# Attention pipeline of a two-layer adaLN kernel: two buffers for the padded values, and the second sequence's scores ahead of the key and query projections

## The chip, the cores and the metric

The kernel runs on one core of one Trainium2 chip. The metric is the device time of one execution in microseconds (us), the median of several runs. The engines are TensorE (PE, with its weight loads as PEld), VectorE (DVE), ScalarE (ACT), GpSimd (POOL) and SyncE (SP).

## The reference

The whole program is two layers of an adaptive-LayerNorm network on x of 16 sequences x 256 positions x 128 features in float32: a retention layer, a mixture of experts by expert choice, a selective-scan layer, and a mixture of experts with two experts per token. The change touches the first of these alone, of which the core is:

```
h = layernorm(x) * (1 + ca) + sa
qT, kT, vT = (h @ Wq.T, h @ Wk.T, h @ Wv.T) in 8 heads of 16
step(S, q, k, v):  S = g * S + k[:, None] * v[None, :];  y = S^T q      (g: one decay for each head)
out = groupnorm(y) over positions and the 16 features of a head, * gn_weight + gn_bias
x = x + ga * (out @ Wo.T)
h2 = layernorm(x) * (1 + cb) + sb;  probs = softmax(h2 @ gate_w)
```

## The kernel before

The program is a row of phases with a barrier between them; `attention_phase` (lines 219 to 730) is the first after the setup. It computes the recurrence in chunks: a sequence of 256 positions is two chunks of 128, scores inside a chunk are masked with the decay, and the state of the first chunk is carried to the second.

The 16 sequences are worked on as 8 pairs, and the pairs pass through a software pipeline of five stages. In round i the engines work on pair i (n0: layer statistics and normalisation), i-1 (n1: transpose, projections), i-2 (n2: scores, masks, results), i-3 (n3: group norm, output, residual, statistics of the new x) and i-4 (n4: second normalisation, router logits, softmax). `rounds` (line 279) writes rounds 0 to 3 and 8 to 11 out, and rounds 4 to 7 as a hardware loop of two turns with two rounds each. A round is called by its i here; TensorE has its first work in round 1.

Nothing but the order in `body` and the semaphores sets the order of work: each engine has its own `body` (DVE line 428, ACT 572, PE 703, POOL 481), goes through it strictly in the order written, and waits on counting semaphores. Within a round TensorE (line 703) does:

1. `turn` (L614): transposes the normalised n1, after ACT's `normalise` of the round before.
2. `states` (L606): the state of the first chunk of n2, after the values' copies.
3. `scores(n2, 0)` (L627): scores of the first sequence of n2. Each sequence has four groups (j) of four products each; a group writes one of three banks, and so the group of index i waits for DVE's mask of index i-3. The first three groups are issued together, the fourth waits for the first mask of its sequence.
4. `group_means` (L636, L637), `turn_again` (L666).
5. `keys_and_queries(n1)` (L643, L646), then `scores(n2, 1)` (L627), then `values(n1)` (L652), which waits until ACT has copied the keys out of the bank that the values write too.
6. `logits(n4)` (L680), after ACT's `second_modulate` (L552); `output(n3)` (L673), after `group_norm` (L540); `first_keys(n1)` (L658), after DVE's decayed queries.
7. `result` for both sequences of n2 (L691, L696): the products of the masked scores with the padded values `vp`.

ScalarE (line 572) does, in this order: `second_norm(n4)` (L500), `modulate(n1)` (L506), `group_rstd(n3)` (L533, L535), `keys_and_queries(n1)` (L514 copies the keys, L517 the queries), `group_norm(n3)` (L540), `layer_rstd(n0)` (L558, L560), `second_modulate(n4)` (L552), `values(n1)` (L522, then L528 into `vp`), `normalise(n0)` (L565), `exponentials(n4)` (L570), `second_rstd(n3)` (L545, L547).

VectorE (line 428) does: group statistics of n3, the state of n2, the masks of the first sequence (L341), `group_variance(n3)` (L361 to L367), `layer_norm(n0)` (L302, L309), `group_affine(n3)` (L373 to L377), the masks of the second sequence, `layer_shift(n0)`, the decayed queries (L321), softmax shift, residual, keys, softmax, second shift.

`vp` holds the values twice with every other head left at zero, so that one product serves two heads at once. It is cleared once, at the phase's start, by DVE. It has one buffer: ACT's `values` waits, for every pair but the first, until the results of the pair before are done (`act.wait_ge(S["y_ps"], n)`, line 525), which come last in TensorE's round.

Of the kernel before, what the change touches and what calls it, by code (L numbers as in the profile page):

```python
# [20 lines left out]
P = 128  # L21
B, L, D = 16, 256, 128
NCH = L // P
# [195 lines left out]
def attention_phase(nc, d, m, ps):  # L219
# [9 lines left out]
    with ExitStack() as ctx:  # L229
        sem = semaphores(nc, ctx)  # L230

        def sb(n, s, dt=F32):
            return ctx.enter_context(nc.sbuf_tensor(n, s, dt))

        Q = 2 * NCH
# [8 lines left out]
        qd = sb("qd", [P, 2, 2, P])  # L244
        kt0 = sb("kt0", [P, 2, D])
        v0 = sb("v0", [P, 2, D])
        vp = sb("vp", [P, 2, Q, D])
        state = sb("state", [P, 2, D])
        prob = sb("prob", [P, 2, 4, 2 * NCH, P])

# [19 lines left out]
        S = {n: sem("a1_" + n) for n in names}  # L270
# [19 lines left out]
        def later(n):  # L290

            return not (isinstance(n, int) and n == 0)
# [198 lines left out]
        def _(act):  # L491
# [4 lines left out]
            def second_norm(n):  # L496
                act.wait_ge(S["x_shift"], n + 1)
                act.wait_ge(S["kept"], n + 1)
                for q in range(Q):
                    act.activation(xb[:, q, :], m.x_res[:, n * Q + q, :], ACT.Identity, bias=xshift[:, q:q + 1],  # L500
                                   scale=xrstd[:, q:q + 1]).then_inc(S["xb"], 1)

            def modulate(n):
                act.wait_ge(S["xT"], n + 1)
                for k in range(2):
                    act.activation(hT[:, k, :], bT[:, k * L:(k + 1) * L], ACT.Identity,  # L506
                                   bias=m.modT[:, 0, 0, bass.ds(2 * n + k, 1)],
                                   scale=m.modT[:, 0, 1, bass.ds(2 * n + k, 1)]).then_inc(S["h"], 1)

            def keys_and_queries(n, w):  # L510
                act.wait_ge(S["k_ps"], n + 1)
                if not (isinstance(n, int) and n < 2):
                    act.wait_ge(S["sc_ps"], 8 * n - 8)
                act.activation(kT[:, w], pairs_of(bP), ACT.Copy).then_inc(S["k_sb"], 1)  # L514
                act.wait_ge(S["q_ps"], n + 1)
                for k in range(2):
                    act.activation(qm[:, w, k], pairs_of(bQ), ACT.Copy, scale=m.const[:, C_PAR + k:C_PAR + k + 1])\  # L517
                        .then_inc(S["qm"], 1)

            def values(n):  # L520
                act.wait_ge(S["v_ps"], n + 1)
                act.activation(v0[:], bP[:, :].rearrange("p (s c d) -> p s c d", s=2, c=NCH)[:, :, 0, :], ACT.Copy)\  # L522
                    .then_inc(S["v_sb"], 1)
                if later(n):
                    act.wait_ge(S["y_ps"], n)
                heads = lambda t: t.rearrange("p (g a d) -> p g a d", a=2, d=DH)
                for k in range(2):
                    act.activation(heads(vp[:, k].rearrange("p q d -> p (q d)"))[:, :, k, :],  # L528
                                   heads(bP[:, :])[:, :, k, :], ACT.Copy).then_inc(S["v_sb"], 1)

            def group_rstd(n):
                act.wait_ge(S["g_var"], n + 1)
                act.activation(glnv[:], gvar[:], ACT.Ln, bias=m.eps[:, 0:1]).then_inc(S["g_ln"], 1)  # L533
                act.wait_ge(S["g_ln"], n + 1)
                act.activation(gr[:], glnv[:], ACT.Exp, scale=-0.5).then_inc(S["g_rs"], 1)  # L535

            def group_norm(n):
                act.wait_ge(S["g_aff"], 2 * n + 2)
                for k in range(2):
                    act.activation(ynT[:, k, :], bY[:, k * L:(k + 1) * L], ACT.Identity, bias=gbi[:, k:k + 1],  # L540
                                   scale=gsc[:, k:k + 1]).then_inc(S["yn"], 1)
# [14 lines left out]
            def layer_rstd(n):  # L556
                act.wait_ge(S["l_mv"], Q * n + Q)
                act.activation(lnv[:], mv[:, :, 1], ACT.Ln, bias=m.eps[:, 0:1]).then_inc(S["l_ln"], 1)  # L558
                act.wait_ge(S["l_ln"], n + 1)
                act.activation(rstd[:], lnv[:], ACT.Exp, scale=-0.5).then_inc(S["l_rs"], 1)  # L560
# [7 lines left out]
            def exponentials(n):  # L568
                act.wait_ge(S["rt_shift"], n + 1)
                act.activation(ex[:], sh[:], ACT.Exp).then_inc(S["rt_exp"], 1)  # L570

            def body(n0, n1, n2, n3, n4, odd):
                if n4 is not None:
                    second_norm(n4)
                if n1 is not None:
                    modulate(n1)
                if n3 is not None:
                    group_rstd(n3)
                if n1 is not None:
                    keys_and_queries(n1, 1 - odd)  # L580
                if n3 is not None:
                    group_norm(n3)
                if n0 is not None:
                    layer_rstd(n0)
                if n4 is not None:
                    second_modulate(n4)
                if n1 is not None:
                    values(n1)
                if n0 is not None:
                    normalise(n0)  # L590
                if n4 is not None:
                    exponentials(n4)
                if n3 is not None:
                    second_rstd(n3)

            rounds(act, body)

        @block.tensor
        def _(pe):
# [40 lines left out]
            def keys_and_queries(n):  # L640
                hf = flat(hT[:])
                pe.wait_ge(S["h"], 2 * n + 2)
                pe.matmul(bP[:, :], m.wk, hf, start=True, stop=True).then_inc(S["k_ps"], 1)  # L643
                if later(n):
                    pe.wait_ge(S["state"], n)
                pe.matmul(bQ[:, :], m.wq, hf, start=True, stop=True).then_inc(S["q_ps"], 1)  # L646

            def values(n):
                hf = flat(hT[:])
                pe.wait_ge(S["k_sb"], n + 1)  # L650
                for q in range(Q):
                    mm = pe.matmul(bP[:, q * D:(q + 1) * D], hf[:, q * P:(q + 1) * P], m.wv, start=True, stop=True)  # L652
                mm.then_inc(S["v_ps"], 1)
# [30 lines left out]
            def result(n, k, w, n3):  # L684
                pe.wait_ge(S["sc_sb"], 8 * n + 4 * k + 4)
                if k == 0:
                    pe.wait_ge(S["state"], n + 1)
                    pe.wait_ge(S["qd"], n + 1)
                    if n3 is not None:
                        pe.wait_ge(S["att"], 2 * n3 + 2)  # L690
                pe.matmul(bY[:, k * L + P:(k + 1) * L], state[:, k, :], qd[:, w, k, :],  # L691
                          start=True, stop=False, skip_group_check=True)
                for c in (1, 0):
                    for j in range(4):
                        for par in range(2):
                            mm = pe.matmul(bY[32 * j:32 * j + 32, k * L + c * P:k * L + (c + 1) * P],  # L696
                                           vp[:, par, k * NCH + c, 32 * j:32 * j + 32],
                                           prob[:, k, j, 2 * c + par, :], start=(c == 0 and par == 0),
                                           stop=(par == 1), skip_group_check=True)
                if k == 1:  # L700
                    mm.then_inc(S["y_ps"], 1)

            def body(n0, n1, n2, n3, n4, odd):
                if n1 is not None:
                    turn(n1)
                if n2 is not None:
                    states(n2)
                if n2 is not None:
                    scores(n2, 0, odd)
                if n3 is not None:  # L710
                    group_means(n3)
                if n4 is not None:
                    turn_again(n4, n1)
                if n1 is not None:
                    keys_and_queries(n1)
                if n2 is not None:
                    scores(n2, 1, odd)
                if n1 is not None:
                    values(n1)
                if n4 is not None:  # L720
                    logits(n4)
                if n3 is not None:
                    output(n3)
                if n1 is not None:
                    first_keys(n1)
                if n2 is not None:
                    result(n2, 0, odd, n3)
                    result(n2, 1, odd, n3)

            rounds(pe, body)  # L730


# [1559 lines left out]
```

## Time and profile before

| | |
|---|---|
| median of 3 runs | 1457.13 us |
| lowest, highest | 1445.59, 1464.18 us |
| the profiled execution's own time | 1469.19 us |
| its span | 1467.0 us |
| mean granted TensorE clock | 0.859 |
| PE busy | 1130.1 us (77%) |
| DVE busy | 893.7 us (61%) |
| ACT busy | 687.8 us (47%) |
| POOL busy | 561.8 us (38%) |

The busy times are sums over the whole program. The span is cut in 40 equal slices of 36.7 us in some lines of the page; a digit there is a share in tenths, 9 for 90% or more. The clock is a share of full speed (2.4 GHz), and its lower level is 0.5 (1.2 GHz). Starts and lengths in the timeline are microseconds from the span's start; what stands in brackets is the engine's idle time just before, and who ended it.

### The profile page before, as it was taken

The numbers are of one execution on the slowest core, as the hardware profiler recorded it, in microseconds if no ns is written. First come the engines' busy times: TensorE is split into PE (matmuls) and PEld (weight loads), VectorE is DVE, ScalarE is ACT, GpSimd is POOL, SyncE is SP. The second block draws the span as 40 slices with busy tenths as digits, with TensorE's granted clock in tenths as the row PEclk, the third lists the DMA queues.
The fourth block names the chain that finished last, engine by engine and source line by source line (L and its number), as shares of the span: only waits on it lengthen the run. The fifth ranks groups of instructions, "written<-read, shape, count | busy, mean of one in ns | idle before, by whom it ended". The sixth has DMA issues, their size and how long they took to land. (4 is left out here: it accounts for less than half of the span.)

```text
span 1467.0 us, 23954 instructions
## 1 busy us (share of the span) xinstructions
PE 1130.1 (77%) x6776; PEld 857.3 (58%) x6777; DVE 893.7 (61%) x1786; ACT 687.8 (47%) x1527; POOL 561.8 (38%) x882
## 2 busy tenths in 40 slices
PE   2887885689978688888888888883374799999860
PEld 1555554334448578777888877773243666666640
DVE  2355553711039599999999999993376633333327
ACT  1334432233324587888778887771241033333320
POOL 1000000300012277777877778770000155555540
PEclk9667775799989789999999999996555599999995
DMA  6000000011010200000000000002310011111115
GB/s 181 0 1 1 0 1 1 0 44 43 29 29 0 58 1 1 1 0 0 0 0 0 0 0 0 0 0 90 97 33 17 6 35 39 36 39 38 38 48 181
DMA packets 41607, 39.87 MB, mean 27 GB/s; under 512 B 4041, under 2 KB 37474, under 8 KB 41202
## 3 DMA queue, kind: packets, MB, share of 16 engines
q1 hardware_dynamic: 32466, 22.37, 5.2%
q0 software_dynamic: 4608, 9.45, 2.3%
q10 hardware_dynamic: 4496, 7.60, 1.5%
q8 instruction: 18, 0.29, 0.1%
q14 instruction: 19, 0.16, 0.0%
HBM read 30.44 MB, written 8.96 MB: 27 GB/s over the span
## 5 line engine op out<-in xcount | busy, mean ns | idle before, releaser
L1181 DVE TENSOR_TENSOR_SCAN s_hs<-s_dA,bank 128x1024 f32<-128x1024 f32 x128 | 291.9, 2280 | 10.2 <-PE bank L1532 10.1
L1409 POOL TENSOR_SCALAR s_dbuT<-s_dtuT,s_BT 128x256 f32<-128x256 f32 x512 | 239.9, 492 | 11.0 <-ACT s_dtuT L1264 8.8
L1292 ACT ACTIVATE s_dA<-s_dt,aneg 128x255 f32<-128x255 f32 x512 | 213.6, 498 | 0.6 <-DVE s_hs L1181 0.4
L1982 POOL DMA_INDIRECT x_xg<-hf_rows,x_src x72 | 69.7, 968 | 236.9 <-issue 170.6
L1532 PE MATMUL bank<-const,s_dbuT 128*128 128x128 f32 x1024 | 139.7, 282 | 26.0 <-POOL s_dbuT L1409 26.0
L1189 DVE TENSOR_TENSOR s_hc<-s_hs,bank 128x1024 f32<-128x1024 f32 x128 | 156.1, 1220 | 5.2 <-PE bank L1520 0.9
L2022 PE MATMUL bank<-w,x_xT 128*128 x288 | 128.4, 569 | 19.0 <-ACT x_xT L2064 16.3
L1550 PE MATMUL bank<-const,s_hc 128*128 128x128 f32 x1024 | 138.0, 280 | 2.2 <-DVE s_hc L1189 2.2
L1532 PEld LDWEIGHTS bank<-const,s_dbuT 128*128 128x128 f32 x1024 | 119.8, 145 | 32.7 <-issue 26.3
L1550 PEld LDWEIGHTS bank<-const,s_hc 128*128 128x128 f32 x1024 | 120.7, 145 | 2.4 <-DVE s_hc L1189 2.4
L2060 ACT ACTIVATE x_a<-bank 128x448 f32<-128x448 f32 x72 | 39.1, 543 | 161.6 <-PE bank L2022 156.7
L484 POOL COPY xn<-xb 128x512 f32 (+1 forms) x8 | 4.9, 612 | 213.3 <-ACT xb L500 213.3
L2022 PEld LDWEIGHTS bank<-w,x_xT 128*128 128x128 f32 x288 | 50.1, 194 | 56.5 <-issue 56.0
L1989 POOL DMA_INDIRECT y_rows<-x_y,x_dst x72 | 71.0, 987 | 29.3 <-issue 22.4
L2044 PE MATMUL bank<-w2d,x_hT 112*128 x576 | 77.8, 278 | 2.6 <-DVE x_y L2092 2.1
L965 POOL COPY yst<-yT 128x512 f32 (+1 forms) x16 | 16.1, 1031 | 166.1 <-POOLq L103 123.2
L920 DVE COPY yT<-bank 128x512 f32 x16 | 11.1, 692 | 110.5 <-PE bank L900 110.5
L2044 PEld LDWEIGHTS bank<-w2d,x_hT 112*128 112x128 f32 x576 | 69.9, 191 | 5.5 <-issue 4.4
L2080 DVE COPY x_src<-from_row 128x1 uint32 (+1 forms) x72 | 11.1, 154 | 100.8 <-PE bank L2031 96.0
L912 ACT ACTIVATE g<-bank 128x512 f32<-128x512 f32 x64 | 38.2, 597 | 58.7 <-PE bank L893 58.7
L893 PE MATMUL bank<-xin,w 128*128 x128 | 59.2, 618 | 5.9 <-DMA w<-in_w 5.9
L1520 PE MATMUL bank<-s_bc,spread 128*128 128x256 bf16 x256 | 50.7, 281 | 16.7 <-DVE s_hc L1189 14.7
(301 smaller groups left out, 2273.6 us busy)
## 6 DMA issues: line engine op xcount, KB each, us to landing
w<-in_w SPq DMA_DIRECT2D x16, 256.0 KB, 3.1
o_yr<-y_rows SPq DMA_DIRECT2D x8, 512.0 KB, 3.9
w<-in_w ACTq DMA_DIRECT2D x1, 3584.0 KB, 13.3
x_res<-in_x SPq DMA_DIRECT2D x4, 512.0 KB
gate<-gates_d SPq DMA_DIRECT2D x2, 1024.0 KB, 5.6
s_gate<-gates_d SPq DMA_DIRECT2D x2, 1024.0 KB, 7.4
hf_rows<-r_rows SPq DMA_DIRECT2D x8, 256.0 KB, 2.2
out<-o_o ACTq DMA_DIRECT2D x8, 256.0 KB, 2.4
```

Source lines behind the costliest of these rows:

```text
L893: pe.matmul(ps[h][:, :], w1[:, k, h * P:(h + 1) * P], m.xin[:, 2 * r + k, a * N:(a + 1) * N], start=True, stop=True).then_inc(hidden[h], 1)
L1181: dve.tensor_tensor_scan(flat(hs[:, j % 2]), flat(dA[:, j % RING]), bDbu[j % 2], 0.0, ALU.mult, ALU.add).then_inc(S["scanned"], 1)
L1189: dve.tensor_tensor(hc[:, j % 2], hs[:, j % 2], bC[:, :].rearrange("p (n t) -> p n t", n=2).unsqueeze(1).broadcast_to([P, NH, 2, L]), ALU. ...
L1292: ins = act.activation(dA[:, j % RING, h, n, 1:], dt[:, k, h, 1:], ACT.Exp, scale=m.aneg[:, h, 2 * j + n:2 * j + n + 1])
L1409: ins = pool.tensor_scalar(dbuT[:, j % RING, c, n, :], dtuT[:, k, c, :], BT[:, k, c, 2 * j + n:2 * j + n + 1], 1.0, ALU.mult, ALU.mult)
L1520: mm = pe.matmul(bC[:, n * L:(n + 1) * L], m.spread[:, 2 * j + n, :], bc[:, k, :], start=True, stop=True)
L1532: mm = pe.transpose(out[:, h, n, c * P:(c + 1) * P], dbuT[:, j % RING, c, n, h * P:(h + 1) * P], ident)
L1550: mm = pe.matmul(part(c, h), hc[:, j % 2, h, n, c * P:(c + 1) * P], ident, is_transpose=True, start=False, stop=(j == SCAN_J - 1 and n == ...
L1982: pool.indirect_dma_start(xg[k][:], None, m.hf_rows[:, :], bass.IndirectOffsetOnAxis(ap=src[k][:, 0:1], axis=0)).then_inc(S["rows"][k], 16)
L1989: pool.indirect_dma_start(m.y_rows[:, :], bass.IndirectOffsetOnAxis(ap=dst[k][:, 0:1], axis=0), y[k][:], None).then_inc(S["sent"][k], 16)
L2022: mm = pe.matmul(ps[2 * k + i][:, 0:I1], xT[:, k, :], m.w13[:, bass.ds(e * 2 + i, 1), :].rearrange("p e i -> p (e i)"), start=True, stop=True)
L2044: mm = pe.matmul(ps[5][:, 0:D], hT[:, k, i, :], m.w2d[:, bass.ds(e * NIC + i, 1), :].rearrange("p e d -> p (e d)"), start=(i == 0), stop=( ...
```

## The change

`vp` gets a second buffer: pairs use the two in turn (w is the parity of the pair's round), and the copy of a pair's values waits for the results of the pair two before it. In TensorE's order, the scores of the second sequence of n2 now come ahead of the key and query projections of n1; the values of n1 follow the projections directly.

```diff
-        vp = sb("vp", [P, 2, Q, D])
+        vp = sb("vp", [P, 2, 2, Q, D])
...
-            def values(n):
+            def values(n, w):
                 act.wait_ge(S["v_ps"], n + 1)
...
-                if later(n):
-                    act.wait_ge(S["y_ps"], n)
+                if not (isinstance(n, int) and n < 2):
+                    act.wait_ge(S["y_ps"], n - 1)
                 heads = lambda t: t.rearrange("p (g a d) -> p g a d", a=2, d=DH)
                 for k in range(2):
-                    act.activation(heads(vp[:, k].rearrange("p q d -> p (q d)"))[:, :, k, :],
+                    act.activation(heads(vp[:, w, k].rearrange("p q d -> p (q d)"))[:, :, k, :],
                                    heads(bP[:, :])[:, :, k, :], ACT.Copy).then_inc(S["v_sb"], 1)
...
-                    values(n1)
+                    values(n1, 1 - odd)
...
-                                           vp[:, par, k * NCH + c, 32 * j:32 * j + 32],
+                                           vp[:, w, par, k * NCH + c, 32 * j:32 * j + 32],
...
                 if n4 is not None:
                     turn_again(n4, n1)
-                if n1 is not None:
-                    keys_and_queries(n1)
                 if n2 is not None:
                     scores(n2, 1, odd)
                 if n1 is not None:
+                    keys_and_queries(n1)
                     values(n1)
```

## Rows read from the trace of the kernel before

**Rows 1.** The page, second part: granted clock of TensorE in 40 slices.

```profile
PEclk9667775799989789999999999996555599999995
```

**Rows 2.** Busy times by round 3 to 8: stretch, length, engines' busy us (count), clock.

```profile
65.09:88.64 23.55, 19.13 (x137) 12.61 (x137) 11.36 (x38) 7.39 (x19) 0.00 (x0) 0.72 0.00 1
88.64:116.36 27.72, 23.59 (x148) 16.85 (x149) 13.12 (x46) 10.17 (x28) 0.61 (x1) 0.62 0.00 1
116.36:141.26 24.90, 20.36 (x149) 14.11 (x149) 13.52 (x49) 10.27 (x28) 0.61 (x1) 0.74 0.01 1
141.26:165.10 23.84, 17.82 (x149) 12.40 (x149) 13.79 (x49) 10.31 (x28) 0.61 (x1) 0.86 0.00 0
165.10:188.68 23.58, 19.26 (x148) 13.89 (x149) 13.34 (x49) 10.18 (x28) 0.61 (x1) 0.78 0.00 0
188.68:211.09 22.41, 19.34 (x148) 13.98 (x149) 12.14 (x40) 8.35 (x23) 0.61 (x1) 0.77 0.00 1
```

**Rows 3.** Timeline, the end of round 6 and the first product of round 7.

```profile
161.59 1.12 PE L696 MATMUL bank<-prob,vp 128*32 128x128 f32 x32
162.78 0.66 ACT L528 ACTIVATE vp<-bank 128x256 f32<-128x256 f32 x2 [5.48 <-PE bank L696]
163.33 1.64 ACT L565 ACTIVATE xn<-x_res,shift,rstd 128x128 f32 x4
165.10 0.65 PE L614 MATMUL bank<-const,xn 128*128 128x128 f32 x4 [2.39 <-ACT xn L565]
```

**Rows 4.** Timeline, the middle of round 7.

```profile
168.31 1.13 PE L627 MATMUL bank<-qm,kT 32*128 32x256 f32 x4 [1.03 <-DVE prob L341]
...
170.08 0.15 DVE L361 COPY gm<-bank 128x4 f32<-128x4 f32 x1
...
170.31 1.79 PE L643 MATMUL bank<-hT,wk 128*128 128x512 f32 x2
...
172.68 0.23 DVE L377 TENSOR_SCALAR gbi<-gbi,gn 128x2 f32<-128x2 f32 x1
173.74 1.18 PE L627 MATMUL bank<-qm,kT 32*128 32x256 f32 x12
...
174.93 2.60 DVE L341 TENSOR_TENSOR prob<-bank,const 128x512 f32<-128x512 f32 x4 [2.03 <-PE bank L627]
175.68 1.12 PE L627 MATMUL bank<-qm,kT 32*128 32x256 f32 x4 [0.77 <-DVE prob L341]
...
176.39 1.02 ACT L552 ACTIVATE h2T<-bank,modT 128x256 f32<-128x256 f32 x2
176.74 1.64 PE L652 MATMUL bank<-wv,hT 128*128 128x128 f32 x8
...
178.16 0.65 PE L680 MATMUL bank<-gate,h2T 128*128 128x8 f32 x3
```

**Rows 5.** Timeline, VectorE at the phase's start.

```profile
23.68 0.91 DVE L296 MEMSET vp<- 128x1024 f32 x1 [4.28 <-PEq L103]
...
28.95 0.87 DVE L302 BATCH_NORM_STATS2 stats<-x_res 128x6 f32<-128x128 f32 x4 [4.36 <-DMA gate<-gates_d]
```

**Rows 6.** Timeline, the middle of round 4.

```profile
93.39 2.07 PE L627 MATMUL bank<-qm,kT 32*128 32x256 f32 x4 [0.76 <-DVE prob L341]
...
96.44 0.16 DVE L361 COPY gm<-bank 128x4 f32<-128x4 f32 x1 [0.25 <-PE bank L637]
97.15 1.91 PE L643 MATMUL bank<-hT,wk 128*128 128x512 f32 x2
99.06 0.23 DVE L377 TENSOR_SCALAR gbi<-gbi,gn 128x2 f32<-128x2 f32 x1
...
100.70 1.84 PE L627 MATMUL bank<-qm,kT 32*128 32x256 f32 x12
...
103.31 0.91 PE L627 MATMUL bank<-qm,kT 32*128 32x256 f32 x3 [0.77 <-DVE prob L341]
103.42 1.02 ACT L552 ACTIVATE h2T<-bank,modT 128x256 f32<-128x256 f32 x2
```

## The prediction

> **What bounds the kernel now.** I read the page's line of TensorE's clock first. The change touches the attention phase alone, which runs from about 30 us to 254 us of a span of 1467.0 us, slices 2 to 7 of 40; there the granted clock moves between 0.6 and 0.9 of full speed [rows 1]. Whatever is won or lost here is a share of some 220 us: 2% of the whole, 29 us, would be 13% of the phase. Next the busy times cut at the first transpose of each round (one pass of TensorE's body, which works on up to five pairs of sequences at different stages). Rounds 3 to 8 take 23.55, 27.72, 24.90, 23.84, 23.58 and 22.41 us; rounds 4 to 7, the full ones, 100.04 together [rows 2]. VectorE and ScalarE are busy little over half of each, TensorE 18 to 24 us of it, so the length is a chain through all three. It also follows the clock: 27.72 us at 0.62, 23.84 us at 0.86 [rows 2].
>
> The chain's links are in the timeline. At a round's end the last value product of TensorE ends at 162.71 (161.59 + 1.12); ScalarE had waited 5.48 us for it before it copies the padded values (0.66), then normalises the next pair (1.64), and TensorE's next transpose starts at 165.10 after 2.39 us idle [rows 3]. Such a pause stands ahead of each of the transposes of rounds 3 to 8, six times. In the middle of a round, the second sequence's scores (173.74) come behind the key and query projections (from 170.31), and VectorE, done with its small work at 172.91, idles 2.03 us until it can mask them [rows 4]. So today the projections cover VectorE's variance, layer statistics and affine, and the scores cover ScalarE's copies of keys and queries.
>
> **The change, part by part.** The second buffer. The values of a pair now wait for the results of two rounds back, which are there. ScalarE can copy and normalise while TensorE makes the results, so the next transpose follows at once. What is late next? After its work for the logits ScalarE needs 0.33 + 0.66 + 1.64 = 2.6 us (the first an estimate, one copy as wide as each of the two that make 0.66); TensorE has logits, output, keys and results ahead, 8.1 us from 178.16 to the round's end at 188.68 less the pause. So all 2.39 us of the pause go, and 0 is the other bound. The larger clear of the buffer doubles 0.91 us on VectorE; that engine then idles 4.36 us for the gates' DMA [rows 5], which hides it. Without this cover it would cost 0.9. No DMA is added or moved.
>
> The scores moved ahead. They start when the fourth mask is there, but the last of its four score groups needs the first mask of its own half, and VectorE takes that only after variance, layer statistics and affine. Now TensorE has nothing to do meanwhile, and behind the waiting group stand both projections, values, logits, output and the second key product. On ScalarE the copy of the keys waits for them, and behind it in order the group norm, the reciprocal root, the second modulation (which the logits need), the values and the normalisation; on VectorE the layer shift waits for ScalarE's root, and behind it the decayed queries.
>
> I compare the links that differ, **at full clock** by round 7 [rows 3, 4]. Leaving: last group of the first half to the key projection, 168.31 to 170.31, 2.00; second scores to their last group, 173.74 to 175.68, 1.94; values to logits, 176.74 to 178.16, 1.42; the pause, 2.39. Sum 7.75. Entering: 168.31 to VectorE's copy of the means at 170.08, 1.77; from there to the end of the affine (172.68 + 0.23), 2.83; first mask to its dependent score group, 174.93 to 175.68, 0.75; and from the end of the query projection (173.74, where the next product starts) to the end of the second modulation (176.39 + 1.02), 3.67, with 0.1 until the logits start. Sum 9.1. The values lie beside that last link. Of the 1.03 us for which the last group of the first half waits on a mask [rows 4] some goes, because VectorE has its softmax of the pair behind it by then: between 0 and 1.03, and I take 0.3, since the group statistics still come first. Net +1.0 us.
>
> **At half clock** by round 4 [rows 6]. Leaving: 93.39 to 97.15, 3.76; 100.70 to 103.31, 2.61; values 1.42 as above, which is short for this clock; the pause 2.39. Sum 10.2. Entering: 93.39 to 96.44, 3.05; to 99.29, 2.85; 0.75; 100.70 to 104.44, 3.74, with 0.1. Sum 10.5. And the last score group now comes ahead of the projections, where the clock was at half, not behind them, where it was full: 2.07 against 1.13 [rows 4, 6], +0.9. Net +1.2. So a full round gets about 1.1 us longer: 4.4 for rounds 4 to 7. Round 3 has no second modulation, its link ends 1.4 us earlier at the group norm: -0.3. Round 8 normalises nothing, so its end holds a smaller pause, which I put at 0.9 in place of 2.39, and VectorE saves the statistics of 0.8: +1.8. Round 2 has neither means nor modulation; bounds -2.4 (the pause alone) and +1.1, I take 0. Sum +5.9.
>
> **The clock** is the unknown price. It went to half (1.2 GHz) by the start of rounds 3 to 5, behind the idle pause, and was full again (2.4 GHz) after a run of products; at half the way from the first transpose (88.64, against 165.10) to the last group is 4.75 us and not 3.21, and the next link 3.05 and not 1.77 [rows 2, 4, 6]: 2.8 us each. The pause goes, so this may come back in three rounds, -8.4; or not, since two new pauses come inside the round (the three free score groups end some 2.4 us before the mask for the fourth, and the values, 1.64 us long, leave 2.1 of the 3.77). I take half, -4.2. Sum of all: +1.7, between -2.5 and +6; a mean clock of the six rounds 0.06 off to either side is, by the 16.2 us per unit worked out below, 6 more: -8 to +12.
>
> The profiled execution took 1469.19 us (span 1467.0), 12 above the median of 1457.13. Added to the median, the forecast is 1459.
>
> **The rivals.** *A gain*: the pause goes and the moved scores cost nothing, because VectorE gets through early and the projections run at full clock. 6 x 2.39 = 14.3: 1443. For it: ScalarE's 5.48 us of waiting, the largest wait in a round [rows 3]. Against: VectorE's 2.03 us of slack [rows 4] is smaller than the 3.4 us of projections that cover it. *Slower by the clock*: the two inner pauses, behind the last score group and ahead of the logits, keep TensorE at half clock through rounds 3 to 8. From 0.62 to 0.86 a round lost 3.88 us, so 16.2 per whole unit; round 4 at 0.50 would be 29.7, new 30.9, four of them 123.5 against 100.04: +23.5. Round 3 (0.72) adds 3.3, round 8 (0.77) 6.2, together 33: 1490. It decides from the point at which the clock is half throughout; at 0.65 in the mean it is only some +12. Against it: with 0.8 of a round busy, full clock was granted again in every round of rows 2. The Trainium skill, "TensorE: Matmul & The Clock Gate", Part 1, says that the throttled state is the default and only activity releases it; by that rule pauses inside the round are what to fear, and the sum would be this rival's. The trace agrees as far as it shows half clock behind its pauses. *The buffer frees nothing*: ScalarE, pushed back by the late projections, still normalises late and the pause stays. Then a round is 1.1 + 2.4 longer, 5 x 3.5: 1475. Against: the 8.1 us of products still ahead.
>
> **How the numbers follow.** Forecast (1451 to 1471 by its bounds; the runs shown spread from 1445.59 to 1464.18) 0.62; gain 0.22; clock 0.09; buffer frees nothing 0.07. The range 1443 to 1475 takes in the gain and the fourth case to about their middles and leaves out the clock. Within 2% (29 us, about what a measurement of this kernel can tell from no change) lies everything but the clock's worst: faster 0.02, same 0.94, slower 0.04.
>
> **What would show it.** In the profile after: no pause between the last value product and the transpose, the values' copies of ScalarE released by the values product and not by the results; VectorE's first mask of the second half with almost no idle time before it, and TensorE waiting some 2.5 us for that mask; TensorE idle 2 to 3 us ahead of the logits, released by the second modulation. Rounds 4 to 7 together 100 to 104 us. It would be wrong if the logits wait under 1 us, if a pause stays ahead of the transpose, or if the mean clock of rounds 3 to 8 moves by more than 0.1.

## The result and the profile after

The changed kernel takes 1465.94 us in the median of 17 runs (1456.98 to 1469.78), the kernel before 1456.57 (1445.59 to 1771.89, 17 runs). The ratio is 1.0065, 95% interval 1.0043 to 1.0087: 9.4 us or 0.65% slower, within 2%, clear of no change. The forecast was 1459 within 1443 to 1475: the direction and the range held, the size did not (9.4 us more, against 2). The profiled execution took 1463.70 us, its span is 1461.5. A few executions run well above the rest of their kernel (before's 1771.89 is one): the medians here and below hold them, the ratios leave them out.

First the granted clock of the changed kernel in 40 slices, the line that answers to [rows 1]. The phase is slices 2 to 7.

```profile
PEclk9777775799989789999999999997555599999995
```

Then its rounds 3 to 8: stretch, length, busy us of PE, PEld, DVE, ACT and POOL, and the clock, against [rows 2].

```profile
62.00:83.29 21.29, 17.67 (x140) 12.04 (x136) 12.60 (x44) 7.53 (x20) 0.00 (x0) 0.76 0.00 1
83.29:109.29 26.00, 20.18 (x152) 14.60 (x149) 13.44 (x49) 10.40 (x28) 0.61 (x1) 0.74 0.00 1
109.29:134.02 24.73, 20.73 (x152) 14.57 (x149) 13.08 (x47) 10.06 (x27) 0.61 (x1) 0.72 0.00 1
134.02:161.41 27.39, 22.32 (x152) 15.71 (x148) 13.84 (x49) 10.20 (x27) 0.61 (x1) 0.69 0.00 0
161.41:187.57 26.16, 20.52 (x152) 14.83 (x148) 13.69 (x51) 10.57 (x28) 0.61 (x1) 0.74 0.00 0
187.57:211.52 23.95, 20.71 (x152) 14.48 (x149) 12.51 (x40) 8.52 (x23) 0.61 (x1) 0.71 0.00 1
```

Rounds 4 to 7 take 104.28 us against 100.04: rounds 3 to 5 got shorter by 2.3, 1.7 and 0.2, rounds 6 and 7 longer by 3.6 and 2.6, round 8 by 1.5. The clock says why it isn't even: round 4 rose from 0.62 to 0.74 and round 6 fell from 0.86 to 0.69.

Now the timeline where round 6 becomes round 7, and ScalarE's copies and normalisation in round 7. It answers to [rows 3].

```profile
160.37 1.12 PE L696 MATMUL bank<-prob,vp 128*32 128x128 f32 x32
161.41 0.66 PE L614 MATMUL bank<-const,xn 128*128 128x128 f32 x4
...
178.88 0.38 ACT L522 ACTIVATE v<-bank 128x256 f32<-128x256 f32 x1
...
179.15 0.67 ACT L528 ACTIVATE vp<-bank 128x256 f32<-128x256 f32 x2
179.68 1.66 ACT L565 ACTIVATE xn<-x_res,shift,rstd 128x128 f32 x4
```

The transpose comes on the heels of the last value product, with no bracket behind it: the pause of 2.39 us is gone. ScalarE copies the values at 179.15, long before the results of 184.58 to 187.57, and waits for nobody.

The middle of round 7 answers to [rows 4].

```profile
164.36 1.12 PE L627 MATMUL bank<-qm,kT 32*128 32x256 f32 x4 [0.76 <-DVE prob L341]
166.13 0.15 DVE L361 COPY gm<-bank 128x4 f32<-128x4 f32 x1
166.44 1.15 PE L627 MATMUL bank<-qm,kT 32*128 32x256 f32 x12
168.72 0.23 DVE L377 TENSOR_SCALAR gbi<-gbi,gn 128x2 f32<-128x2 f32 x1
168.86 1.88 DVE L341 TENSOR_TENSOR prob<-bank,const 128x512 f32<-128x512 f32 x3
169.60 2.07 PE L627 MATMUL bank<-qm,kT 32*128 32x256 f32 x4 [2.00 <-DVE prob L341]
171.60 2.08 PE L643 MATMUL bank<-hT,wk 128*128 128x512 f32 x2
...
177.97 1.02 ACT L552 ACTIVATE h2T<-bank,modT 128x256 f32<-128x256 f32 x2
...
179.04 1.88 PE L680 MATMUL bank<-gate,h2T 128*128 128x8 f32 x8 [2.68 <-ACT h2T L552]
```

Both new waits are there with their releasers: TensorE idles 2.00 us for VectorE's mask, where VectorE had idled 2.03 for TensorE, and 2.68 us for ScalarE's second modulation. The last score group and the key projection behind the first pause, and the logits behind the second, run at half clock (2.07, 2.08 and 1.88 us; the group at full clock is 1.12).

Round 7 is not every round. Ahead of the logits TensorE waits 1.58 to 2.83 us in rounds 4 to 8, but ahead of the last score group it waits 2.0 us only in rounds 4 and 7, and 0.76 to 0.80 in rounds 5, 6 and 8. There the three free groups already run at half clock and take 2.10 us instead of 1.15. Round 5:

```profile
114.58 2.10 PE L627 MATMUL bank<-qm,kT 32*128 32x256 f32 x12
117.47 2.07 PE L627 MATMUL bank<-qm,kT 32*128 32x256 f32 x4 [0.80 <-DVE prob L341]
```

### The profile page after: what moved, and what is told of

Same layout as the page of the kernel before. It is cut to its first block and busy times, and to the rows that moved or that the text cites. A ratio compares the mean times of both kernels' runs of the same rounds, so it can differ in the third digit from the quotient of the medians.

```text
span 1461.5 us, 23954 instructions
## 1 busy us (share of the span) xinstructions
PE 1126.1 (77%) x6776; PEld 856.4 (59%) x6777; DVE 895.0 (61%) x1786; ACT 687.6 (47%) x1527; POOL 561.7 (38%) x882
## 5 line engine op out<-in xcount | busy, mean ns | idle before, releaser
L2021 PE MATMUL bank<-w,x_xT 128*128 x288 | 126.1, 561 | 18.5 <-ACT x_xT L2063 15.3
L627 PE MATMUL bank<-qm,kT 32*128 32x256 f32 x256 | 51.8, 513 | 15.9 <-DVE prob L341 15.8
```

The source lines that it names most:

```text
L627: mm = pe.matmul(bS[i % 3][:, c * 2 * P:(c + 1) * 2 * P].rearrange("p (a t) -> p a t", a=2), kT[rows, w, k, c * P:(c + 1) * P], qm[rows, w ...
L2021: mm = pe.matmul(ps[2 * k + i][:, 0:I1], xT[:, k, :], m.w13[:, bass.ds(e * 2 + i, 1), :].rearrange("p e i -> p (e i)"), start=True, stop=True)
```

## The experiments

A kernel with a part of the change keeps everything else of the kernel before or after, as it says.

**1. The second buffer alone** (the changed kernel with TensorE's old order):

```diff
+                if n1 is not None:
+                    keys_and_queries(n1)
                 if n2 is not None:
                     scores(n2, 1, odd)
                 if n1 is not None:
-                    keys_and_queries(n1)
                     values(n1)
```

> The second buffer alone, TensorE's order as before. Chain theory (each link priced by the engine that sets it): the six pauses of 2.4 us ahead of the transposes go, and 0.9 in round 8; nothing enters. Some 15 us less than the kernel before, ratio about 0.990; if rounds 3 to 5 also start at full clock, up to 23 us less, 0.984. Rival (clock theory: the loss of the changed kernel is a lower mean clock, whatever the order): no clear gain, 0.995 to 1.000. In the trace under the chain theory: values' copies released by the values product, no idle time ahead of the transposes, rounds 4 to 7 together 88 to 92 us.

Measured 1427.64 us, ratio 0.9802 (0.9754 to 0.9851): some 28 us faster, by the medians more than the chain theory's upper end of 23 (0.984, which the interval still takes in), and far from the rival. Its repeat on another chip, told below, gave 0.9814. The two rows are rounds 4 and 5 of its profile, which was the slowest of the six executions (1440.90 us).

```profile
75.11:96.04 20.93, 19.19 (x152) 13.90 (x149) 13.39 (x49) 10.32 (x28) 0.61 (x1) 0.76 0.00 1
96.04:117.04 21.00, 19.28 (x152) 14.45 (x148) 13.09 (x48) 10.23 (x27) 0.61 (x1) 0.76 0.01 2
```

TensorE is busy 19.2 of 21 us: here it is the bound. Six pauses of 2.3 to 2.4 us and one of 0.9 are 15 of the 28 us. The rest is put down to the clock, since rounds 2 to 8 now all begin at full clock; experiment 6 checks it.

**2. The moved scores alone** (the kernel before, with the new order and its one buffer: the diff of experiment 1 the other way round).

> The moved scores alone, with the one buffer of before. Chain theory: the pause of 2.4 us stays and the entering links (VectorE's chain ahead of the masks, ScalarE's chain ahead of the logits) come on top: 5.9 of the prediction's sum plus 14.3 plus 0.9, some 21 us more than before, ratio about 1.014. Rival (the parts don't add: the pause would be hidden by ScalarE's late work in any order): about the changed kernel's 1.0065.

Measured 1482.69 us, ratio 1.0192 (1.0144 to 1.0241): 28 us slower, where the chain theory had 21 (1.014, just outside the interval). The rival is out. The timeline at the end of round 7 has the old pause.

```profile
201.67 0.66 ACT L528 ACTIVATE vp<-bank 128x256 f32<-128x256 f32 x2 [6.97 <-PE bank L696]
...
203.91 0.66 PE L614 MATMUL bank<-const,xn 128*128 128x128 f32 x4 [2.32 <-ACT xn L565]
```

The new ones stand beside it: in rounds 4 to 7 TensorE waits 0.76 to 1.55 us for the last score group's mask and 1.95 to 2.83 us for the second modulation. So the buffer alone gains 28 us, the order alone loses 28, and together they lose 9.4, not 0. Why they don't add is in experiment 6.

**3. ScalarE's second modulation ahead of its key and query copies**, in the changed kernel:

```diff
+                if n4 is not None:
+                    second_modulate(n4)
                 if n1 is not None:
                     keys_and_queries(n1, 1 - odd)
...
                     layer_rstd(n0)
-                if n4 is not None:
-                    second_modulate(n4)
```

> The changed kernel with ScalarE's second modulation moved ahead of its copies of keys and queries. Chain theory: the logits no longer wait for the query copies, the group norm and the root; about 2.1 us less in each of rounds 4 to 8, 10 us less than the changed kernel, ratio to before about 0.999. The output's wait for the group norm comes next, hidden by values and logits within some tenths. Rival (clock theory): below 2 us of change, 1.005 to 1.007.

Measured 1443.29 us, ratio 0.9909 (0.9875 to 0.9944): 22.6 us below the changed kernel, twice the 10 expected. Logits and output in round 5, and that round:

```profile
117.62 0.96 PE L680 MATMUL bank<-gate,h2T 128*128 128x8 f32 x8
...
118.94 1.16 PE L673 MATMUL bank<-wo,ynT 128*128 128x128 f32 x8 [0.35 <-ACT ynT L540]
```

```profile
103.99:124.06 20.07, 16.45 (x153) 11.66 (x149) 13.27 (x49) 10.14 (x27) 0.61 (x1) 0.91 0.01 2
```

The logits wait no more, and the output waits 0.35 us for the group norm, as expected. Rounds 4 to 7 (21.82, 20.07, 22.60, 21.50) sum to 85.99, 4.6 less each, where the pause was 2.2 to 2.8. The rest came with the clock: 0.77, 0.91, 0.77 and 0.76 where it was 0.69 to 0.74. Over rounds 1 to 8 TensorE's busy time fell from 146.24 to 131.14 us for the same work.

**4. VectorE's layer statistics behind the masks**, in the changed kernel:

```diff
-                if n0 is not None:
-                    layer_norm(n0)
                 if n3 is not None:
                     group_affine(n3)
                 if n2 is not None:
                     masks(n2, 1)
+                if n0 is not None:
+                    layer_norm(n0)
```

> The changed kernel with VectorE's layer statistics of n0 moved behind the masks of the second sequence. Chain theory: the mask that the last score group waits for comes 1.3 to 1.4 us earlier in each of rounds 2 to 7, 8 us less than the changed kernel, ratio to before about 1.001; the layer shift waits for ScalarE's root anyway (5.65 us of idle there in the changed kernel). Rival (ScalarE's root chain or the score products at half clock are what the group really waits for): below 2 us of change, 1.005 to 1.007.

Measured 1460.6 us, ratio 1.0039 (1.0012 to 1.0066): some 4 to 5 us below the changed kernel, between the two expectations. The interval meets that of the change, so the gain itself is not clear of the noise, and the profile, the slowest of twelve executions (1469.66 us), cannot show it: its rounds 1 to 8 take 179.78 us against 179.23. Two places of its timeline, rounds 5 and 7, tell why it was at most half:

```profile
113.83 0.23 DVE L377 TENSOR_SCALAR gbi<-gbi,gn 128x2 f32<-128x2 f32 x1
114.73 1.89 DVE L341 TENSOR_TENSOR prob<-bank,const 128x512 f32<-128x512 f32 x3 [0.67 <-PE bank L627]
115.47 2.07 PE L627 MATMUL bank<-qm,kT 32*128 32x256 f32 x4 [0.76 <-DVE prob L341]
...
166.83 2.07 PE L627 MATMUL bank<-qm,kT 32*128 32x256 f32 x4 [1.21 <-DVE prob L341]
```

At 166.83 the wait shrank from 2.00 to 1.21. At 115.47 VectorE was early and itself waited 0.67 us, because the score products ran at half clock (2.10 us for three groups, 1.15 at full): there the products are the bound, and an earlier mask buys nothing. In the changed kernel only rounds 4 and 7 had the long wait for an earlier mask to shorten.

**5. Both of these**, in the changed kernel.

> The changed kernel with the second modulation early on ScalarE and the layer statistics late on VectorE, together. Chain theory: each shortens another pause, so the gains add: the 22 us of the first and 5 us or more of the second below the changed kernel, ratio to before 0.985 or less; with both pauses short TensorE is the bound, and the second buffer in the old order (0.980) may be reached, 0.975 to 0.987. Rival (only one of the two pauses counts, as the chain has room for one): as the early modulation alone, 0.991.

Measured 1429.36 us, ratio 0.9838 (0.9804 to 0.9871). By the ratios that is 33 us below the changed kernel, where the two alone gave 23 and 4: the gains at least add, and the rival (0.991) is out. The new order comes near the old one with the buffer (0.9802), within its interval, but not past it.

**6. The phase by itself.** Four kernels leave out everything after the attention phase: the kernel before, the changed one, the buffer alone and the order alone.

```diff
-    build(nc, d, out)
+    build(nc, d, out, phases=2)
```

> Leaves out everything after the attention phase; the residual is written out instead. The kernel before's order. Its time is set-up, phase and output alone; both theories: some 290 us, the base of the three next to it. It shows how much of the 20 us spread of the whole kernel's runs comes from this phase: under the chain theory with a clock that falls differently in each execution, a spread of 5 us or more.

> The same cut, with the whole change. Chain theory: 9 us more than the cut kernel before, since the whole kernels differ by 9.4 in the median and nothing outside the phase was changed. Rival (part of the 9.4 lies behind the phase, in a clock or an alignment that the phase's end sets): 1 to 4 us more, as the two profiled executions show (179.2 against 178.2 us from round 1 to round 9).

> The same cut, with the second buffer alone. Chain theory with the clock: 24 to 28 us less than the cut kernel before, 14 of it the six pauses and the rest rounds that keep full clock. Rival (the whole kernel's 28 us come partly from behind the phase): 15 to 20 us less.

> The same cut, with the moved scores alone. Chain theory: 20 us more than the cut kernel before (the prediction's links and the pause that stays), with lower clock behind the new pauses up to 28. Rival (behind the phase): under 15.

Medians of 4 runs each: before 253.74 us (245.64 to 254.33), change 264.78 (261.50 to 265.74), buffer 225.40 (217.62 to 239.84), order 284.38 (281.25 to 290.78). The cut came out shorter than the 290 I had put. The differences are +11.0, -28.3 and +30.6, near the chain theory with the clock (+9, -24 to -28, +20 to +28). Four runs are few: by the lowest of each they are +15.9, -28.0 and +35.6. But even the nearest runs of before and change lie 7.2 us apart, so the rival of 1 to 4 us is out, and the change's time is in the phase. The parts don't add, either way: -28.3 and +30.6 make +2.3 where the change is +11.0.

The profiles of the four say why. Here are their rounds 1 to 8, TensorE's busy time in them, and the sum of the waits in brackets in TensorE's timeline over rounds 2 to 8, in us:

| cut kernel | rounds 1 to 8 | TensorE busy | its waits |
|---|---|---|---|
| before | 166.96 | 132.92 | 30.9 |
| buffer alone | 140.16 | 122.33 | 15.9 |
| order alone | 193.77 | 146.37 | 44.4 |
| change | 179.87 | 148.21 | 29.6 |

The work of TensorE is the same in all four, so a longer busy time is a lower clock. The buffer alone takes out 15 us of waits and 11 us of busy time. The order alone puts in 13.5 us of each. The change has no more waits than before; its waits only stand elsewhere, inside the round, and its busy time is 15.3 us longer. In these profiles its whole loss is clock. And against the order alone, the buffer again takes out 15 us of waits but no busy time (148.21 against 146.37): while the inner pauses stay, the clock's half of its gain is not to be had. That is why the parts don't add.

The cut kernel before, profiled at 253.89 us, near its own median, also shows what the prediction's base was. Rounds 2 and 4, and the sum of rounds 1 to 8; below it the sums in the cut changed kernel, the buffer alone and the order alone.

```profile
42.45:59.98 17.53, 13.58 (x125) 9.34 (x125) 8.74 (x25) 5.84 (x14) 0.00 (x0) 0.89 0.00 1
...
83.57:105.87 22.30, 17.75 (x149) 12.41 (x149) 13.02 (x46) 10.19 (x28) 0.61 (x1) 0.85 0.00 1
...
sum 166.96, PE 132.92 PEld 91.72 DVE 86.80 ACT 68.20 POOL 3.07; mean PE 16.62 PEld 11.47 DVE 10.85 ACT 8.53 POOL 0.38
```

```profile
sum 179.87, PE 148.21 PEld 102.94 DVE 87.77 ACT 68.24 POOL 3.06; mean PE 18.53 PEld 12.87 DVE 10.97 ACT 8.53 POOL 0.38
...
sum 140.16, PE 122.33 PEld 85.61 DVE 86.82 ACT 68.47 POOL 3.06; mean PE 15.29 PEld 10.70 DVE 10.85 ACT 8.56 POOL 0.38
...
sum 193.77, PE 146.37 PEld 100.74 DVE 86.67 ACT 67.42 POOL 3.07; mean PE 18.30 PEld 12.59 DVE 10.83 ACT 8.43 POOL 0.38
```

Round 4 is 22.30 us at a clock of 0.85 here and was 27.72 at 0.62 in [rows 2], by the same instructions. The eight rounds take 166.96 here; in the whole kernel before's profile they took 178.17, 11.2 more. The changed kernel's take 179.87 cut and 179.23 whole: its two profiles agree, those of the kernel before don't.

**7. Filler in the changed kernel's two pauses.** Products that nobody reads, in rounds 4 to 8:

```diff
+            FILL = (4, 6)
...
+                    pe.matmul(bank[:, 256:384], ident, m.const[:, C_TRI:C_TRI + P], start=True, stop=True)
...
+                    if i == 7 and filled:
+                        fill(bP, FILL[0])
...
                 if n4 is not None:
+                    if n1 is not None:
+                        fill(bM, FILL[1])
                     logits(n4)
```

> The changed kernel with products nobody reads in TensorE's two pauses of rounds 4 to 8: four of 128x128x128 ahead of the last score group (where the group waits for VectorE's mask) and six ahead of the logits (where they wait for ScalarE). Clock theory: the pauses lower the clock for the stretches behind them, so with the pauses filled logits, output, keys and results run at full clock, 2 to 3 us less in each of five rounds, 8 to 14 us less than the changed kernel although more work is done; ratio to before 0.997 to 1.001. Chain theory without the clock: the filler fits in the pauses at best and overruns them at half clock, so no gain, or up to 1 us more in a round: ratio 1.006 to 1.010.

Measured 1452.23 us, ratio 1.0007 (0.9986 to 1.0029), against 1.0065 (1.0043 to 1.0087) without: with fifty products more (ten a round, each with two records in the trace), the kernel is 0.6% or 8 us faster, and the intervals don't meet. The chain theory without the clock is out. Rounds 4, 5, 6 and 8:

```profile
84.13:106.23 22.10, 18.68 (x172) 14.06 (x169) 13.44 (x49) 10.77 (x29) 0.61 (x1) 0.92 0.00 1
106.23:127.76 21.53, 18.92 (x172) 14.34 (x169) 13.32 (x47) 9.61 (x26) 0.62 (x1) 0.92 0.01 2
127.76:155.03 27.27, 23.58 (x173) 16.92 (x169) 13.84 (x49) 10.21 (x27) 0.62 (x1) 0.75 0.00 0
...
179.77:199.38 19.61, 17.28 (x172) 13.13 (x168) 12.16 (x41) 8.31 (x21) 0.62 (x1) 1.00 0.00 1
```

Where the clock held (0.92, 0.92, 1.00) a round lost 3.9, 3.2 and 4.3 us; round 7 (0.79) lost 1.4 and round 6 nothing. The Trainium skill, "TensorE: Matmul & The Clock Gate", Part 1, has activity as what releases the throttle, and these rows agree: work without use, put into a pause, raises the clock of the useful work behind it.

**8. Filler in the buffer's version**, three products ahead of the last score group of the first sequence, in rounds 2 to 9, and that version without it on the same chip:

```diff
+                    if i == 3:
+                        fill(bP, 3)
                     if i >= 3 or later(n):
                         pe.wait_ge(S["sc_sb"], 8 * n + i - 2)
```

> The second buffer alone, with three products nobody reads ahead of the last score group of the first sequence, where TensorE waits 0.76 us for VectorE's first mask in every round. Clock theory (even this short pause is what takes the clock down for means, projections and second scores): the projections run at full clock, 1 to 2 us less in each of rounds 3 to 8, some 8 us less than the second buffer alone. Rival (the score products, not the pause, leave the clock low, or the pause is too short to count): no gain, and 0 to 0.5 us more in each of eight rounds where the filler outlasts the pause.

> The second buffer alone once more, on the same chip as the one with the filler, as its comparison: ratio to before 0.980 within 0.005, some 28 us less; a spread of 15 us or more between its runs if its time depends on where the clock falls.

Measured 1419.93 us with filler, ratio 0.9760 (0.9725 to 0.9794), and 1430.11 without, 0.9814 (0.9776 to 0.9852): 8 us less by the ratios and 10 by the medians, as the clock theory had it, though the intervals overlap by a little. Rounds 4 to 6 with it:

```profile
71.73:91.05 19.32, 18.36 (x159) 14.33 (x155) 13.39 (x49) 10.32 (x27) 0.61 (x1) 0.82 0.01 2
91.05:108.88 17.83, 16.87 (x159) 12.95 (x155) 13.06 (x48) 10.28 (x27) 0.62 (x1) 0.90 0.00 1
108.88:126.55 17.67, 15.36 (x159) 11.47 (x155) 13.61 (x49) 10.32 (x27) 0.62 (x1) 1.00 0.00 0
```

and rounds 5 and 6 without:

```profile
94.51:111.13 16.62, 14.50 (x152) 10.73 (x149) 13.35 (x49) 10.27 (x27) 0.62 (x1) 1.00 0.01 2
111.13:134.74 23.61, 20.81 (x152) 15.13 (x148) 14.02 (x51) 10.38 (x28) 0.62 (x1) 0.71 0.00 0
```

At full clock a round without filler is shorter by a microsecond (16.62 against 17.67). What the filler buys is that a round is less often at 0.71: neighbours without it differ by 7 us. The gain is not in each round, as I had expected: between these two profiles, rounds 2 and 6 got 4.4 and 5.9 us shorter, rounds 4 and 5 got 2.7 and 1.2 longer. This is the fastest version of all, 2.4% below the kernel before.

## Why the prediction was right, and where it was not

**The links of the chain.** Three of the four entering links came out to a hundredth. Round 7 after: group to copy of the means 166.13 - 164.36 = 1.77 (foreseen 1.77), to the end of the affine 2.82 (2.83), mask to group 0.74 (0.75). The fourth, from the end of the query projection to the end of the second modulation, took 3.82 (3.67). The pause ahead of the transposes went, as said. The inner pauses were put at 2.4 and 2.1 us; round 7 has 2.00 and 2.68, but the first of them is 0.8 us in three of rounds 4 to 8. The larger clear of the buffer was hidden: VectorE's wait for the gates shrank from 4.36 to 3.50 us.

That rounds 4 to 7 came out 4.24 us longer between the two profiles, foreseen 4.4 before the clock, looks better than it is. The kernel before's profile has a round 4 of 27.72 us. Between the cut kernels' profiles the same four rounds differ by 11.3 us (104.61 and 93.28). The agreement is luck.

**The step that was off: the clock, "I take half, -4.2".** The links at fixed clock gave +5.9, and the clock was to give 4.2 back. It took instead. Rounds 3 to 5 did begin at full clock, as hoped, but the two inner pauses cost more clock than the removed one gave. In the cut kernels' profiles the mean clock of rounds 3 to 8 falls from 0.793 to 0.718. By the prediction's own price, 16.2 us per unit and round, that is 6 x 16.2 x 0.075 = 7.3 us more, and 5.9 + 7.3 = 13.2 against 12.9 measured between the two. The term had the wrong sign.

**The base hid it.** In the two whole profiles the mean clock of these rounds barely moves (0.75 and 0.73), and rounds 1 to 8 take 179.23 - 178.17 = +1.1 us, near the +1.7 foreseen. That is because the -8.4 was priced on an unlucky execution of the kernel before, 12 us over its median: its rounds 1 to 8 took 11.2 us more than in the cut kernel, 9.8 of them in rounds 2 and 4. Its mean clock over the whole program, 0.859, is below all twenty executions of the kernel before that ran beside experiments 1 to 4 (0.862 to 0.875). Not all of the 12 us need lie in the phase. Span less rounds 1 to 8 is 1288.8 us in that profile and 1275.6 to 1288.2 in nine others of whole kernels, so a few may lie outside. The sum was then added to the median, where that low clock no longer was. So the forecast fell 7 us short, and stayed in its range because the range had room for the clock.

**The rivals.** The gain fell: the moved scores cost as much as the chain said and more. The clock rival had the mechanism right, as the filler and the busy times of experiment 6 show, but not its price: the clock of the changed rounds is 0.69 to 0.76, not 0.5. That the buffer frees nothing fell at the first row. None of the cases had it that the buffer alone is worth 28 us, twice its pauses: I had priced a pause by its idle time and the clock behind it as a chance of one half.

**What stays open.** What exactly drops the clock in a given round. A pause does not always do it: before, 2.3 to 2.4 us stand ahead of each of rounds 3 to 8, but only 3 to 5 start at half clock. In experiment 3, round 5 has the highest clock of rounds 4 to 7 (0.91) with a pause of 2.00 us in it, and the same buffer version has rounds of 16.62 and 23.61 us one behind the other. That pauses cost clock in the sum is shown; which one costs it in which round is not.

```profile
112.17 1.12 PE L627 MATMUL bank<-qm,kT 32*128 32x256 f32 x4 [2.00 <-DVE prob L341]
```

Round 6 is the slowest of rounds 4 to 7 in many versions (27.39 us in the changed kernel, 23.61 in the buffer's). It follows the turn of the hardware loop, where VectorE spends 0.87 us without waiting for anything that the profile shows (0.86 to 0.88 in five profiles looked at). Without filler there, TensorE then waits 1.6 to 2.3 us ahead of the first sequence's last group, where the rounds beside it wait 0.7 to 1.0. In the cut buffer version round 6 is 1.0 us longer than round 4 (19.30, 18.27) at the same clock and busy time. No run took the loop away.

## What to carry to other kernels

Price a wait on the critical engine by its idle time and, beside it, by what it does to the engine's clock. In this phase, which sits between TensorE's two clock levels, 15 us of pauses taken out were worth 27 us, and 13.5 put in cost 27. But the second half is not sure: with other pauses left in the round, the same 15 us were worth only 14. So moving a pause is not free even where the sum of pauses stays the same. Two edits that touch the same chain are to be measured one by one: here one of them carried all of the gain and the other turned it into a loss. And before a sum against one profile is carried to the median, look whether that execution's distance from the median lies in the very phase that changes; the clock by round shows it.

## What the runs showed of the hardware that I had not expected

Useless work can make a kernel faster. Ten unread products a round in the changed kernel's pauses gained 8 us, with intervals apart. Three a round in the buffer's version, ahead of a group that waits 0.76 us in most rounds and 1.8 in round 6, gained 8 to 10 us, with intervals that overlap a little; in its profile rounds 2, 3 and 6 ran at a granted clock of 1.00. Whether the filled wait or the added work did it, no run separates.

And a phase of some 220 us can spread by much of what a 1457-us kernel spreads. The cut buffer version's runs differ by 22 us (217.62 to 239.84), as much as the whole one's (1418.58 to 1440.90), with one and the same program. But it is not the rule: the cut kernels before, changed and with the order alone spread by 8.7, 4.2 and 9.5 us in four runs each, and the whole kernel before by 22 in sixteen.
